# Half of a dense product moved into the encoder steps, the rest of it ahead of the mixing streams, with attention scores one tile ahead

## The chip, the cores and the metric

The kernel runs on one core of one Trainium2 chip. The time is the device time in microseconds (us) of the slowest core, here of the only one. It is one program with one launch. The engines are named as in the profile: PE (TensorE), DVE (VectorE), ACT (ScalarE), POOL (GpSimd) and SP (the queue that issues most transfers).

## The reference, cut to what matters

A batch of 1024 rows `r_x` (2048 wide) goes through two encoders (real and imaginary), a complex attention over four positions, a mixing of the four positions, a measurement, and three dense layers. The first of these takes the tower's output and `r_x` itself:

```python
def enc(W1, b1, g, be, W2, b2):
    h = gelu(_ln(x @ W1.T + b1, g, be))              # 2048 -> 2048
    return (h @ W2.T + b2).reshape(B, 4, 512)
sr, si = enc(er...), enc(ei...)
qr, qi = sr @ Wq_r.T, si @ Wq_i.T                    # k and v the same way
ar = qr.kr + qi.ki ;  ai = qi.kr - qr.ki             # per row and head, 4 x 4
w  = softmax(sqrt(ar**2 + ai**2 + 1e-8) * HD**-0.5)
out_r, out_i = w @ vr, w @ vi
attn_r, attn_i = out_r @ Wo_r.T, out_i @ Wo_i.T
R = attn_r @ int_Wr - attn_i @ int_Wi                # per position; I alike
...                                                  # cosines, norm, measurement -> z
h = relu(concatenate([z, r_x]) @ W_top1 + b_top1)    # 2560 -> 512
y = relu(h @ W_top2 + b_top2) @ W_top3
```

"The dense product" below is the part `r_x @ W_top1[512:]`: 16 chunks of 128 input columns for each half of the batch.

## The kernel before, in words

**Precision.** Each 32-bit product is three PE products (`three()`, lines 1383 to 1385): high by high, high by low and low by high. ACT rounds a loaded chunk (`raw`) to its high part (`high()`, L969), and the low part is either made by POOL (`low()`, L715) or, for weights seen before, loaded from a scratch in DRAM by a transfer that ACT's queue issues (L967). A chunk of weights or of x is 128x512. Against four 128-row tiles it is 12 matmuls. Chunks pass through a ring of four buffers (`raw`, `w_hi`, `w_lo`); a buffer is free again when PE has used it (`chunk_used`), and SP reloads `raw` when ACT has read it (`reload()`, L331).

**Stages.** The batch is worked in two halves of 512 rows (four tiles of 128). `encoder_step(t)` runs four times (half 0 real, half 0 imaginary, half 1 real, half 1 imaginary). A step does the first layer (four column blocks m, 64 chunks, PSUM banks 0 and 1 in turn), then the layer norm of its hidden rows on DVE, transposes on PE (`turn_hidden`, L1408), GELU on ACT, the low part on DVE (L1874), the second layer (64 chunks) and the q, k and v products (L1903 evicts them through `stage` to `qkv_scratch`). I call the point between the last block of the first layer and the first product of the second layer **the joint**.

**Attention.** It is done by DVE and POOL while PE works on something else. For the second half, a tile's scores come in four groups of heads (`late_scores(tile, g)`, L1771 to L1783, real and imaginary together, the purely real part was done before), then magnitude and softmax (`late_magnitude`, `late_weights`, L1792 to L1826, with two functions of ACT, L991 and L993), and then the values weighted: 16 groups of tile and heads, 11 on POOL (`late_value`, L791 to L797) and five on DVE (`OWN`, `own()`, L1935 and L1937). The results go to `att_scratch`.

**Mixing.** `streams(half)` has four streams n = 0 to 3, one for each position. A stream turns the attention output (32 transposes), multiplies by `wo` (two products of 48 matmuls) and by `int_w` (four products of 48 matmuls), and its R and I go to `ri_scratch`. DVE makes the low parts at three places of a stream (L1687 x8, L1689 x4, L1689 x4) and subtracts into `rstage` (L1965). Between these stand the three "pieces" of `attention(n)`. All engines follow a fixed order written out in the code; nothing is scheduled at run time, and each engine stops at the first wait that is not met.

**Where the dense product stands before.** All 16 chunks of half 0 come between `streams(0)` and `streams(1)` (`dense(0)`); in that stretch DVE does its five own value groups and POOL its last ones. All 16 chunks of half 1 stand in the last-but-one stage (`cosines`), six ahead of its 16 blocks and ten inside them (`AHEAD_DENSE = 6`), followed by four tail chunks. In these steps the weights `top1` come with a loaded low part, x with a low part by POOL.

**The start of `streams(1)`** needs all of the second half's attention: ACT waits for the stores of POOL's and DVE's values, issues `at_load(1, 0)` (L1123), then does `magnitudes(0, 0)` (L1191 to L1195, of a transfer that SP issues then), and only then the stream's highs and copies.

## Time and profile before

| | |
|---|---|
| three runs | 3122.13, 3128.09, 3131.91 us; median 3128.09 us |
| the profiled execution | 3133.36 us, its span 3131.6 us |
| PE busy | 2922.2 us (93% of the span), 12768 matmuls |
| DVE, ACT, POOL busy | 1424.7 (45%), 957.6 (31%), 1435.4 us (46%) |
| mean granted clock of PE | 0.971 |
| encoder steps | 0 to 2045.9 us |
| `streams(0)` | 2051.2 to 2375.9 us |
| `dense(0)` | 2375.9 to 2472.4 us |
| `streams(1)` | 2472.4 to 2777.5 us |
| cosines, tails | to the end |

Shares of the span by slice of 1/40 (a digit is tenths): PE is at 8 and 9 nearly everywhere and falls to 7 in slices 30 and 31, which are 2349 to 2427 us, `dense(0)`. Idle time of another engine costs nothing by itself; what PE waits for is what counts, and how long it then runs at the lower of its two clocks.

### The profile page before, as it was taken

What the parts mean: (1) busy time and instruction counts of PE and PEld (TensorE: products, weight loads), DVE (VectorE), ACT (ScalarE), POOL (GpSimd) and SP (SyncE); (2) the same over time, 40 slices, a digit from 0 to 9 for tenths busy, and PEclk for the clock granted to TensorE, in tenths of its full rate; (3) what the DMA queues carried; (4) which work ended last, traced back from release to release, by engine and by line L of the source; (5) the groups of instructions that cost most, each with busy time, mean ns of one, the idle gap of its engine ahead of it and who ended that gap; (6) DMA issues with size and microseconds to landing.
All of it is one profiled execution on the core that took longest, in us unless ns stands there. A gap on an engine that the chain in (4) does not pass through costs nothing.

```text
span 3131.6 us, 36584 instructions
## 1 busy us (share of the span) xinstructions
PE 2922.2 (93%) x12768; PEld 2369.2 (76%) x12768; DVE 1424.7 (45%) x1650; ACT 957.6 (31%) x1550; POOL 1435.4 (46%) x1342
## 2 busy tenths in 40 slices
PE   8989999989999898999999999988897789989998
PEld 7878887878888777888777788867775577766676
DVE  0130021122012276612166668778887577747515
ACT  3243312334310325330122531022332434434224
POOL 7545524645535207555103647308888244444200
PEclk9999999999999999999999999999998899999899
DMA  8767756877764877775677687777766755454131
GB/s 269 241 198 241 229 188 210 269 226 213 240 208 148 267 222 213 240 209 168 216 234 219 200 255 238 219 245 241 246 201 200 257 187 189 161 155 144 51 94 41
DMA packets 439521, 641.32 MB, mean 205 GB/s; under 512 B 42049, under 2 KB 168001, under 8 KB 438850
## 3 DMA queue, kind: packets, MB, share of 16 engines
q1 hardware_dynamic: 325088, 425.82, 44.1%
q10 hardware_dynamic: 108290, 197.11, 19.4%
q0 software_dynamic: 5984, 16.32, 1.9%
q8 instruction: 93, 1.52, 0.2%
q14 instruction: 66, 0.54, 0.1%
HBM read 462.39 MB, written 176.72 MB: 204 GB/s over the span
## 4 chain that ended last, share of the span: by engine, by line
PE 67%; POOL 9%; DMA 8%; issue 6%; DVE 6%; SPq 2%; ACT 2%; ACTq 0%; POOLq 0%; DVEq 0%
PE ps L1383 21%; PE ps L1385 21%; PE ps L1384 21%; DMA raw<-enc_w 2%; POOL pv L791 2%; DMA w_lo<-late_lo_scratch 2%; DMA raw<-xs 2%; POOL pv L795 2%; POOL w_lo L715 1%; DVE prod L1723 1%; DMA qk<-qkv_scratch 1%; PE ps L1408 1%; POOL a_lo L715 1%; DVE dots L1727 1%; POOL strength L820 1%
## 5 line engine op out<-in xcount | busy, mean ns | idle before, releaser
L969 ACT ACTIVATE w_hi<-raw 128x512 fp32r<-128x512 f32 x780 | 484.6, 630 | 1386.2 <-PE ps L1385 1014.1
L1383 PE MATMUL ps<-w_hi,a_hi 128*128 128x512 f32 x1568 | 619.3, 395 | 47.1 <-DMA w_lo<-enc_lo_scratch 14.2
L1383 PE MATMUL ps<-a_hi,w_hi 128*128 128x512 f32 x1456 | 585.0, 402 | 55.5 <-DVE a_lo L1687 23.4
L1384 PE MATMUL ps<-w_lo,a_hi 128*128 128x512 f32 x1568 | 615.1, 392 | 0.0
L1385 PE MATMUL ps<-w_hi,a_lo 128*128 128x512 f32 x1568 | 615.0, 392 | 0.0
L715 POOL TENSOR_TENSOR w_lo<-raw,w_hi 128x512 fp32r<-128x512 f32 x312 | 409.6, 1315 | 366.4 <-ACT w_hi L969 364.7
L1385 PE MATMUL ps<-a_hi,w_lo 128*128 128x512 f32 x1456 | 575.8, 395 | 0.0
L1384 PE MATMUL ps<-a_lo,w_hi 128*128 128x512 f32 x1456 | 575.5, 395 | 0.0
L1383 PEld LDWEIGHTS ps<-w_hi,a_hi 128*128 128x128 f32 x1568 | 297.5, 190 | 123.3 <-issue 37.4
L1383 PEld LDWEIGHTS ps<-a_hi,w_hi 128*128 128x128 f32 x1456 | 279.1, 192 | 121.0 <-issue 47.6
L1385 PEld LDWEIGHTS ps<-w_hi,a_lo 128*128 128x128 f32 x1568 | 297.1, 189 | 62.7
L1384 PEld LDWEIGHTS ps<-w_lo,a_hi 128*128 128x128 f32 x1568 | 297.6, 190 | 61.1
L791 POOL TENSOR_TENSOR pv<-sm,vv 128x512 f32<-128x512 f32 x128 | 148.9, 1164 | 402.6 <-DVE sm L1819 313.5
L1385 PEld LDWEIGHTS ps<-a_hi,w_lo 128*128 128x128 f32 x1456 | 278.5, 191 | 60.0
L1384 PEld LDWEIGHTS ps<-a_lo,w_hi 128*128 128x128 f32 x1456 | 278.9, 192 | 57.6 <-issue 1.0
L1383 PE MATMUL ps<-w_hi,s_hi 128*128 128x512 f32 x768 | 298.8, 389 | 0.0
L1384 PE MATMUL ps<-w_lo,s_hi 128*128 128x512 f32 x768 | 298.8, 389 | 0.0
L1385 PE MATMUL ps<-w_hi,s_lo 128*128 128x512 f32 x768 | 298.7, 389 | 0.0
L1903 DVE TENSOR_TENSOR stage<-ps,rows 128x512 f32<-128x512 f32 x192 | 119.2, 683 | 317.4 <-PE ps L1385 310.8
L1842 DVE TENSOR_TENSOR hid<-ps,rows 128x512 f32<-128x512 f32 x64 | 39.7, 683 | 457.1 <-PE ps L1385 457.1
L795 POOL TENSOR_TENSOR pv<-pv 128x256 f32<-128x256 f32 x216 | 201.4, 932 | 16.9
L1689 DVE SCALAR_TENSOR_TENSOR s_lo<-ps,cols,s_hi 128x512 fp32r<-128x512 f32 x64 | 43.6, 744 | 340.4 <-ACT s_hi L980 340.4
(176 smaller groups left out, 3466.5 us busy)
## 6 DMA issues: line engine op xcount, KB each, us to landing
raw<-enc_w SPq DMA_DIRECT2D x560, 256.0 KB, 3.6
enc_lo_scratch<-w_lo SPq DMA_DIRECT2D x280, 256.0 KB, 3.6
w_lo<-enc_lo_scratch ACTq DMA_DIRECT2D x280, 256.0 KB, 3.4
qkv_scratch<-stage ACTq DMA_DIRECT2D x192, 256.0 KB, 2.6
w_lo<-late_lo_scratch ACTq DMA_DIRECT2D x184, 256.0 KB, 3.2
qk<-qkv_scratch SPq DMA_DIRECT2D x156, 256.0 KB, 5.6
raw<-xs SPq DMA_DIRECT2D x96, 256.0 KB, 3.9
late_lo_scratch<-pre_lo SPq DMA_DIRECT2D x72, 256.0 KB, 3.5
```

Source lines behind the costliest of these rows:

```text
L715: pool.tensor_tensor(lo, raw[:, j, 0:width], hi.bitcast(F32), ALU.subtract)\
L791: pool.tensor_tensor(pv[:, :].rearrange("p (a d) -> p a d", d=HD), weights[:, :, None].broadcast_to([P, 8, HD]), v[:, c].rearrange("p m (h ...
L795: pool.tensor_tensor(pv2[:, :], pv[:, 0:2 * P], pv[:, 2 * P:4 * P], ALU.add).then_inc(pv_step, 1)
L820: pool.indirect_dma_start(strength[:, b, f, :], None, tables[f], bass.IndirectOffsetOnAxis(ap=ids_sb[:, N * b + f:N * b + f + 1].bitcast(U ...
L969: act.activation(dst, raw[:, j, 0:width], ACT.Identity).then_inc(hi_done, 1)
L1383: pe.matmul(out, lh, rh, start=start, stop=False)
L1384: pe.matmul(out, lh, rl, start=False, stop=False)
L1385: return pe.matmul(out, ll, rh, start=False, stop=stop)
L1408: last = pe.transpose(bank(s, b)[:, i * P:(i + 1) * P], src, ident[:, :])
L1689: ins = dve.scalar_tensor_tensor(out=lo, in0=bank(s, b), scalar=bias, in1=hi.bitcast(F32), op0=ALU.add, op1=ALU.subtract)
L1842: dve.tensor_tensor(hid[:, b, m * 512:(m + 1) * 512], bank(s, b), rows[:, m * 512:(m + 1) * 512], ALU.add).then_inc(bank_free[s], 1)
L1903: dve.tensor_tensor(stage[:, b, :], bank(s, b), rows[:, D * w:D * (w + 1)], ALU.add).then_inc(bank_free[s], 1)
```

## The change

It does five things together.

1. Each encoder step takes four chunks of the dense product (`KD = 4`) after its first layer, with x as it lies in `a_hi` and `a_lo`, in PSUM banks 0. The imaginary steps read the x chunks in another order (`chunk_k`), so that `a_hi[0..3]` holds chunks 4 to 7 there. DVE evicts the partial sum through `stage` to a new scratch; the imaginary step loads the real one's partial and adds it. So chunks 0 to 7 of each half are done in the encoder steps.
2. Chunks 8 to 15 of half 0 (`DK = 8`) stand ahead of `streams(0)` (`first_dense`).
3. Chunks 8 to 15 of half 1 stand in `cosines`, four ahead and four inside; the tail chunks start at block 8.
4. The last two groups of scores of tile 0 and its weights are done ahead of the streams, and stream n carries the scores of tile n + 1.
5. POOL takes 12 groups of values (tiles 0 to 2), DVE the four of tile 3: three as pieces of the last stream, one behind it.

```diff
+DK = KX // 2
-OWN = [(0, 3), (1, 3), (2, 3), (3, 3), (3, 2)]
-POOL_VALUES = 11
+OWN = [(3, 0), (3, 1), (3, 2), (3, 3)]
+POOL_VALUES = 12
-AHEAD_DENSE = 6
+AHEAD_DENSE = 4
+TAIL_AT = 8
...
+            dense_quads(0, 0, 1)
...
             for b in range(BT):
-                sp.wait_ge(stored[b], 16 * STEPS * 3 * N + 16)
+                sp.wait_ge(stored[b], 16 * STEPS * UNITS_STEP + 16)
             mix_qk(0, 3)
-            late_v(0, 0)
-            late_v(0, 1)
+            late_v(0)
+            late_v(1)
+            dense_quads(0, 2, 4)
+            top_load(0)
+            mix_qk(1, 0)
+            mix_quads(0, 0, (0,))
+            mix_qk(1, 1)
...
@@ PE, encoder_step, behind the first layer
+                banks(0, f0 + 8)
+                for k in range(KD):
+                    split(c0 + (2 * KX + 3 * KH + k), 4 * KH + k, k)
+                    weight_stationary(0, a_hi[:, k, :], a_lo[:, k, :], k, k == 0, k == KD - 1)\
+                        .then_inc(chunk_used, 1)
...
@@ PE, order of the stages
+            first_dense()
             streams(0)
-            dense(0)
             streams(1)
...
@@ DVE, encoder_step, behind normalise(0, b)
+                dve.wait_ge(chunk_used, u0 + (4 * KH + KD))
+                if t % 2:
+                    dve.wait_ge(part_loaded, 64 * (t // 2) + 64)
+                for b in range(BT):
+                    dve.wait_ge(stored[b], 16 * t * UNITS_STEP + 16)
+                    if t % 2:
+                        ins = dve.tensor_tensor(stage[:, b, :], bank(0, b), stage[:, b, :], ALU.add)
+                    else:
+                        ins = dve.tensor_copy(stage[:, b, :], bank(0, b))
+                    ins.then_inc(bank_free[0], 1)
...
@@ DVE, the streams of half 0
-            for n in range(N):
-                stream(0, n, attention(n))
-                if n < N - 1:
-                    late_scores(n + 1, 1)
-            for k in range(len(OWN)):
-                own(k)
-            dense(0)
+            late_scores(0, 2)
+            late_scores(0, 3)
+            late_weights(0)
+            dense(0)
+            for n in range(N - 1):
+                stream(0, n, attention(n))
+                late_weights(n + 1)
+            stream(0, N - 1, (lambda: own(0), lambda: own(1), lambda: own(2)))
+            own(3)
...
@@ ACT, ahead of the streams of half 0
+            dense_highs(0, 1, DK // 2)
+            softmax(BT)
             for n in range(N):
-                stream(0, n, n + BT, last=n == N - 1)
-            dense_highs(0, 0, 7)
+                stream(0, n, n + BT + 1 if n < N - 1 else None, last=n == N - 1)
```

How the instructions stand, engine by engine. PE at the joint, before: the last matmuls of the first layer (`w_hi` of `a_hi`), then the transposes of the hidden rows.

```order
L1383 MATMUL ps<-w_hi,a_hi 128x512
L1384 MATMUL ps<-w_lo,a_hi 128x512
L1385 MATMUL ps<-w_hi,a_lo 128x512
L1440 ISA
L1441 REGISTER_ALU
L1408 MATMUL ps<-ident,hid 128x128 x4
```

PE at the joint in the changed kernel, where the same lines have other numbers (L1401 to L1403 are the three products, L1426 the transposes):

```order
L1401 MATMUL ps<-a_hi,w_hi 128x512
L1402 MATMUL ps<-a_lo,w_hi 128x512
L1403 MATMUL ps<-a_hi,w_lo 128x512
L1464 ISA
L1465 REGISTER_ALU
L1426 MATMUL ps<-ident,hid 128x128 x4
```

The last matmuls ahead of the transposes are now those of the dense product (x moving against `top1`); 48 of them stand between the first layer and the transposes.

DVE around the end of the first stream, before (`qk` and `dots` are scores, `sm`, `mx` and `wts` softmax and weights, `rstage` the stream's result):

```order
L1779 TENSOR_TENSOR prod<-qk 128x1024
L1783 TENSOR_REDUCE dots<-prod 128x16
L1804 TENSOR_REDUCE mx<-sm 128x32
L1805 TENSOR_TENSOR sm<-sm,mx 128x128
L1807 TENSOR_REDUCE mx<-sm 128x32
L1808 RECIPROCAL mx<-mx 128x32
L1826 TENSOR_TENSOR wts<-sm,mx 128x128
L1965 TENSOR_TENSOR rstage<-rstage,ps 128x512 x4
L1771 TENSOR_TENSOR qk_63<-qk_63 128x512
```

And in the changed kernel, at the same place:

```order
L2000 TENSOR_TENSOR rstage<-rstage,ps 128x512 x4
L1820 TENSOR_TENSOR sm<-dots_r,dots 128x128
L1821 TENSOR_TENSOR sm<-dots,dots_r 128x128
L1822 TENSOR_TENSOR sm<-sm,dots 128x128
L1823 TENSOR_TENSOR sm<-sm 128x128
L1824 TENSOR_TENSOR sm<-sm 128x128
L1825 SCALAR_TENSOR_TENSOR sm<-sm 128x128
L1832 TENSOR_REDUCE mx<-sm 128x32
L1833 TENSOR_TENSOR sm<-sm,mx 128x128
L1835 TENSOR_REDUCE mx<-sm 128x32
L1836 RECIPROCAL mx<-mx 128x32
L1852 TENSOR_TENSOR wts<-sm,mx 128x128
```

The weights have moved behind `rstage`, where a group of scores stood; the next row is the low parts of the next stream (`a_lo`, x8). Two groups of scores now stand ahead of `rstage` in each of the first three streams.

DVE behind the last stream of half 0, before: the end of the softmax, `rstage`, then the 40 rows of the five own value groups (a multiply `prod` and a sum `ao` in turn).

```order
L1808 RECIPROCAL mx<-mx 128x32
L1826 TENSOR_TENSOR wts<-sm,mx 128x128
L1965 TENSOR_TENSOR rstage<-rstage,ps 128x512 x4
L1935 TENSOR_TENSOR prod<-wts,vv_0_59 128x1024
L1937 TENSOR_REDUCE ao_0_61<-prod 128x256
```

In the changed kernel, inside the last stream:

```order
L1970 TENSOR_TENSOR prod<-wts,vv_0_59 128x1024
L1972 TENSOR_REDUCE ao_0_61<-prod 128x256
L1717 SCALAR_TENSOR_TENSOR a_lo<-ps,mcols,a_hi 128x512 x4
L1970 TENSOR_TENSOR prod<-wts,vv_1_60 128x1024
L1972 TENSOR_REDUCE ao_1_62<-prod 128x256
```

The own groups of tile 3 have moved in between the low parts of the last stream; only the fourth stands behind `rstage`.

## Rows read from the trace of the kernel before

**Rows 1.** Busy time by stage: window, length, engines with counts, clock, DMA, GB/s.

```profile
2045.90:2375.90 330.00, 293.15 (x1280) 239.69 (x1280) 264.99 (x274) 100.16 (x172) 224.17 (x238) 0.95 0.73 228
...
2375.90:2472.40 96.50, 55.41 (x193) 41.77 (x192) 60.75 (x40) 28.43 (x45) 53.02 (x44) 0.80 0.84 265
```

**Rows 2.** What PE waited for at the joints: total us, times, longest.

```profile
PE ps L1408 <- DVE hid L1862: 34.0, 4, 8.5
```

**Rows 3.** PE at a joint: start, length, engine, line, operation, [idle before, releaser].

```profile
195.56 3.58 PE L1408 MATMUL ps<-ident,hid 128*128 128x128 f32 x16 [8.50 <-DVE hid L1862]
...
199.06 0.49 PE L1383 MATMUL ps<-a_hi,w_hi 128*128 128x512 f32 x1
```

**Rows 4.** DVE at the same joint.

```profile
187.09 2.48 DVE L1842 TENSOR_TENSOR hid<-ps,rows 128x512 f32<-128x512 f32 x4 [38.66 <-PE ps L1385]
...
198.23 0.69 DVE L1874 TENSOR_TENSOR a_lo<-gf,a_hi 128x512 fp32r<-128x512 f32 x1 [1.89 <-ACT a_hi L1065]
```

**Rows 5.** Windows behind a joint, and in a full stretch.

```profile
192.00:199.00 7.00, 3.44 (x16) 3.27 (x16) 4.57 (x14) 4.03 (x7) 0.00 (x0) 0.51 0.55 189
...
300.00:400.00 100.00, 100.00 (x443) 82.84 (x442) 7.94 (x12) 29.66 (x49) 52.75 (x41) 1.00 0.77 236
```

**Rows 6.** PE starting again after waits of different lengths.

```profile
2417.99 0.77 PE L1383 MATMUL ps<-w_hi 128*128 128x512 f32 x1 [4.81 <-POOL w_lo L715]
...
2440.94 0.47 PE L1383 MATMUL ps<-w_hi 128*128 128x512 f32 x1 [2.24 <-POOL w_lo L715]
...
2550.47 0.60 PE L1383 MATMUL ps<-a_hi,w_hi 128*128 128x512 f32 x1 [3.28 <-DVE a_lo L1687]
```

**Rows 7.** PE: first turn and first product, first half; first product, second half.

```profile
2051.23 5.25 PE L1408 MATMUL ps<-ident,at_in 128*128 128x128 f32 x26 [5.34 <-DMA at_in<-att_scratch]
...
2059.46 0.79 PE L1383 MATMUL ps<-a_hi,w_hi 128*128 128x512 f32 x1 [2.32 <-DMA w_lo<-late_lo_scratch]
...
2477.50 0.49 PE L1383 MATMUL ps<-a_hi,w_hi 128*128 128x512 f32 x1
```

**Rows 8.** DVE: low parts in a stream; magnitude and weights of the last tile.

```profile
2222.41 4.87 DVE L1687 TENSOR_TENSOR a_lo<-ps,a_hi 128x512 fp32r<-128x512 f32 x8
...
2241.42 2.72 DVE L1689 SCALAR_TENSOR_TENSOR a_lo<-ps,mcols,a_hi 128x512 fp32r<-128x512 f32 x4
...
2258.00 2.72 DVE L1689 SCALAR_TENSOR_TENSOR a_lo<-ps,mcols,a_hi 128x512 fp32r<-128x512 f32 x4
...
2342.86 1.07 DVE L1792 TENSOR_TENSOR sm<-dots_r,dots 128x128 f32<-128x128 f32 x1
...
2350.47 0.90 DVE L1826 TENSOR_TENSOR wts<-sm,mx 128x128 f32<-128x128 f32 x1
```

**Rows 9.** DVE: the first and the last of the 40 rows of own values.

```profile
2367.49 1.22 DVE L1935 TENSOR_TENSOR prod<-wts,vv 128x1024 f32<-128x1024 f32 x1
...
2433.02 2.03 DVE L1937 TENSOR_REDUCE ao<-prod 128x256 f32<-128x1024 f32 x1
```

**Rows 10.** POOL: starts of two value groups, two groups apart.

```profile
2201.01 1.05 POOL L791 TENSOR_TENSOR pv<-wts,vv_b 128x512 f32<-128x512 f32 x1 [8.92 <-DVE wts L1826]
...
2251.38 1.05 POOL L791 TENSOR_TENSOR pv<-wts,vv_b 128x512 f32<-128x512 f32 x1 [0.17 <-POOL ao L797]
```

**Rows 11.** Before the second half: last store of values; ACT at the end of magnitudes.

```profile
2443.66 0.98 SPq L567 DMA_DIRECT2D att_scratch<-ao  x2
...
2465.27 1.06 ACT L1195 ACTIVATE yq<-mm 128x1024 f32<-128x1024 f32 x1
```

**Rows 12.** PE in cosines: a dense step, sums of blocks 1, 10 and 11.

```profile
2800.85 0.79 PE L1383 MATMUL ps<-w_hi 128*128 128x512 f32 x1 [4.49 <-DMA w_lo<-late_lo_scratch]
...
2825.47 1.96 PE L1558 MATMUL ps<-uz,sblock 128*128 128x512 f32 x4 [3.52 <-issue]
...
2903.36 1.88 PE L1558 MATMUL ps<-uz,sblock 128*128 128x512 f32 x4
...
2912.69 1.88 PE L1558 MATMUL ps<-uz,sblock 128*128 128x512 f32 x4
```

340 lines of the change are left out of this document (171 added, 169 removed).

## The prediction, made before the changed kernel was timed

> **What bounds the kernel now.** I read the shares of the span first, then PE's waits, then the stretches by window, then each stretch in order of time. In a full stretch PE starts 443 matmuls in 100 us, 0.226 us each, and nothing else matters there [rows 5]. So the question at each part of the change is how long PE stands. Three places are touched. At the four joints PE waits 8.5 us for DVE's normalised rows [rows 2, 3]. Between `streams(0)` and `streams(1)` PE works 55.4 of 96.5 us, at a mean granted clock of 0.80 [rows 1]. And in `streams(0)` DVE is busy 265 of 330 us and POOL 224, beside a PE that also waits [rows 1]: the attention of the second half is a chain on DVE nearly as long as the streams are. A matmul taken from one place and put in another is worth nothing by itself; what counts is whether it lies where PE stood.
>
> **The joints.** Before, the first layer ends at 195.56 - 8.50 = 187.06 and the second layer's first product starts at 199.06: 12.0 us [rows 3]. After, PE fills the wait with 48 matmuls, 48 x 0.226 = 10.8 us, longer than the 8.5 us, so the transposes follow at once. But DVE now has the eviction of four banks behind that product, 2.5 us as for `hid` [rows 4], then two normalisations (I take 0.5 each), then the first `a_lo`, 0.7 [rows 4], with 0.5 for what passes between the engines: 4.2 us from the end of the dense product to the next product. So 10.8 + 4.2 = 15.0 against 12.0: +3.0 a joint, +12 in all, while 192 of 384 dense matmuls are done. Bounds: +1 a joint if the evictions lie beside the transposes and only the GELU counts (the `a_lo` waited 1.9 for ACT [rows 4]), +10.8 if the wait stays as it was. The stores of the partial (four of 256 KB a step) and their loads hide beside a second layer in which PE never waits; with that cover gone they would cost some 4 us a step.
>
> The clock is the second term here. After the 8.5 us wait it is granted at 0.51, that is mostly the lower level, 1.2 GHz, until about 199, and the 16 transposes take 3.6 us [rows 3, 5]. That disappears with the wait. A wait of some 2 us is left behind the transposes. After 2.24 us of waiting, the next matmul took 0.47 us, after 3.28 us 0.60 and after 4.81 us 0.77 [rows 6]. I take no drop at 2.3 us. The Trainium skill (TensorE: Matmul & The Clock Gate, "A second HAM failure mode: psum-queue depth-cycling") says that short idle times between groups of matmuls can make the clock swing between its levels. By it, the joints would drop again; the rows neither show nor exclude that at this length, and it is a rival below.
>
> **From the end of step 3 to the second half.** The end of step 3 is E = 2051.23 - 5.34 = 2045.9; the first product of the second half starts at 2477.50, E + 431.6 [rows 7]. After:
> - The first dense step needs a low part from DRAM. Before, the first product waited for one until 2059.46, E + 13.6 [rows 7]; it is now issued some 1 to 3 us sooner: E + 11.
> - Eight dense steps. In the undisturbed part of `dense(0)` six steps (72 matmuls) took 2440.94 - 2417.99 = 22.95 us, 3.8 each [rows 6]: 30.6. Bounds 2.7 (12 x 0.226) and 6.0 (96.5 / 16 [rows 1]).
> - DVE's eviction, 2.5, and some 3 for the tile's softmax, which ACT can do only behind its last dense highs and DVE does ahead of the eviction: first turn at E + 47, against E + 5.3.
> - From here DVE is the chain. It reaches its third set of low parts in the first stream after 5 (turn and copy) + 4.9 + 14.1 + 2.7 + 14.1 = 41 us. 14.1 is a group of scores beside POOL: 2241.42 - 2222.41 - 4.87; the next is 2258.00 - 2241.42 - 2.72 = 13.9 [rows 8].
> - From one third set to the next: 2.7 + two groups 28.2 + `rstage` 2.5 + weights 8.5 (2350.47 + 0.90 - 2342.86 [rows 8]) + 4 until ACT's copies of the next turn (ACT does the softmax ahead of them) + 4.9 + 14.1 + 2.7 + 14.1 = 81.7. Twice: 163.4. It needs one stream of PE in the same time, 288 x 0.226 = 65 and the turns, so PE waits.
> - Into the last stream the two groups are own values. Five groups took 2433.02 + 2.03 - 2367.49 = 67.6, 13.5 each [rows 9], so 80.5.
> - Then PE's two products before `rstage` (96 x 0.226 = 21.7, with its start 22.5), `rstage` 2.5, the fourth own group 13.5: 38.5.
> - The handover: the last store was issued at 2443.66, magnitudes ended at 2465.27 + 1.06, 22.7 later [rows 11]; before, dense steps lay beside it and now nothing does. Then ACT's highs and copies, DVE's first low part, 4.5: 27.2.
>
> Sum: 47 + 41 + 163.4 + 80.5 + 38.5 + 27.2 = 397.6 against 431.6: **-34**. POOL isn't late: a value group takes (2251.38 - 2201.01) / 2 = 25.2 us [rows 10], twelve 302, from E + 43 to E + 345, while DVE ends at E + 370. Bounds for the stretch: -65 if the scores run as without POOL and the head is fed at once, -5 if the dense steps go at 6.0 and each handover slips by 4.
>
> **The cosines.** Two steps fewer ahead of the blocks. From 2800.85 to 2825.47, 24.6 us, five steps and two sums of 1.4 pass, 4.4 a step [rows 12]: -8.7. From block 1 to block 10 a block takes (2903.36 - 2825.47) / 9 = 8.65; block 10, with no step beside it but with DVE's eviction of 2.5, takes 2912.69 - 2903.36 = 9.3, so 6.8 without [rows 12]. Six more blocks are without a step: 6 x 1.85 = -11. Together **-20** (bounds -8.7, if DVE's own chain in a block is no shorter than the block, and -25, the whole of the 96 matmuls and the stall). The block loads and `top_load(1)` move nothing, DMA is at half load there.
>
> **The sum.** +12 - 34 - 20 = -42 us, on the profiled execution's own 3133.4 us: 3091.4. The median of the runs is 5.3 below that execution, so the forecast is **3087 us**.
>
> **Rivals.**
> (a) The clock falls at the joints after all, and in the head of the mixing. Nine matmuls at the lower level after a wait cost 9 x 0.2 = 1.8; four joints 7, the head's steps 3: 3097. For it: 0.60 after only 3.28 us [rows 6]. Against: 0.47 after 2.24.
> (b) The head starves. SP's order puts the second pair of dense quads behind the wait for the last q/k/v stores, two loads of scores and four of values. At 6.0 a step [rows 1] it is 8 x 2.2 = 18 more, less what DVE did meanwhile: about +15, 3102.
> (c) The joint keeps its wait: the four dense chunks come late, or the hidden rows do, since DVE, not PE, sets them. Then PE does 10.8 more at each joint and gains nothing: +31 instead of +12, and with some of (b) 3118. Against it: chunks of the first layer are loaded ahead as before, in the same ring. This is also the case in which the change doesn't do what it says.
> (d) Slower. The chain on DVE in `streams(0)` is what decides: 14 groups of scores, 4 of values, weights behind `rstage` so that ACT's softmax stands ahead of its copies. If every DVE operation is lengthened by POOL, which now works beside it without a pause from E + 43 (two rows apart, a group of scores has taken 14.1 and 13.9 [rows 8]), the chain of 323 us must grow by 13%, 42 us, for the gain to be gone; a group of scores would then take 16. At 17, 3139. For it: the overlap is now complete. Against: those two rows already are with POOL busy.
>
> **How the numbers follow.** Forecast as summed, 0.50; (a) 0.15; (b) 0.17; (c) 0.10; (d) 0.08. A change within 0.3% (9.4 us, about what a measurement of this kernel can tell from none) is 3118.7 to 3137.5. Faster: 0.50 + 0.15 + 0.17 + a third of (c) = 0.85; the rest of (c) and a part of (d) within: 0.09; slower 0.06. The likeliest case alone spans 3070 to 3105. The range goes from 3062, where half of the low bound of the stretch comes true, to 3115, which takes in (a) and (b) and leaves (c) and (d) out.
>
> **What would show it.** In the changed profile: PE's wait for `hid` of 34.0 us is gone, and a wait of about 2 us behind each set of transposes is there; 15.0 us from the first layer's end to the second layer's first product. First turn near E + 47, streams 80 to 82 us apart, POOL's last value 25 us before DVE's last own group, and PE idle for 40 to 50 us ahead of the second half, waited for by ACT's copies behind `magnitudes`. The clock low behind that wait. Blocks 4 to 7 and 12 to 14 of the cosines at 6 to 7 us. It is wrong if PE still waits 8 us at a joint, if a group of scores takes 16 us or more, or if POOL ends behind DVE.

## The result, and the profile after

The changed kernel takes **3083.4 us** (median of four runs, 3073.5 to 3088.9) against 3128.0: a ratio of **0.9853, 95% interval 0.9833 to 0.9874**, faster by 1.5%. The forecast was 3087 us, the range 3062 to 3115. Two later series, each with its own runs of the kernel before, gave 0.9869 (0.9854 to 0.9884) and 0.9847 (0.9825 to 0.9870). The profiled execution took 3083.1 us, its span 3081.3, against 3133.4 and 3131.6.

The page of the changed kernel, its shares of the span in 40 slices (tenths of a slice, then PE's granted clock):

```profile
PE   8999999999999999999989999988999799988998
DVE  0131021104012167551226655887999686766515
PEclk9999999999999999999999999999999899999999
```

The two digits of 7 that PE had in slices 30 and 31 have become one, in slice 31. DVE and POOL are as busy as before (1418.8 and 1436.7 us): the gain is not less work, but where it lies. PE's waits in the changed kernel (total us, times, longest):

```profile
PE ps L1401 <- DMA w_lo<-late_lo_scratch: 34.8, 12, 14.0
PE ps L1401 <- DVE a_lo L1715: 25.3, 9, 4.6
PE ps L1426 <- DMA at_in<-att_scratch: 21.8, 1, 21.8
PE ps L1401 <- DVE a_lo L1911: 12.0, 4, 3.7
```

The 34.0 us for `hid` [rows 2] are gone. The last row is what stands at the joints instead (`a_lo` is the low part that DVE makes). The third row is the handover to the second half, one wait.

The same stages by window (window, length, PE, PE loads, DVE, ACT, POOL with counts, clock, DMA share, GB/s), from the end of step 3 to the end of the first half's streams, and from there to the first transposes of the second half:

```profile
2065.53:2423.57 358.04, 315.40 (x1376) 258.37 (x1376) 310.11 (x302) 109.16 (x188) 286.45 (x296) 0.94 0.78 245
2423.57:2445.34 21.77, 0.00 (x1) 0.00 (x1) 4.57 (x3) 6.25 (x8) 2.34 (x1) 0.61 0.92 264
```

Against [rows 1]: the 96.5 us in which PE worked 55 have become 21.8 in which it does nothing, and the stretch ahead, with the eight dense steps, has grown by 28 us. DVE is now busy for 310 of 358 us, POOL for 286.

By stage, with E the end of step 3, the profiled executions differ by:

| stretch | before | after | difference | forecast |
|---|---|---|---|---|
| start to E | 2045.9 | 2065.5 | +19.6 | +12 |
| E to the first product of the second half | 431.6 | 386.4 | -45.2 | -34 |
| from there to the first transposes of `sup` (streams 1) | 302.2 | 304.0 | +1.8 | 0 |
| from there to the first product of the tails (cosines) | 189.0 | 163.6 | -25.4 | -20 |
| tails | | | -1.1 | 0 |
| sum | | | -50.3 | -42 |

**The joint.** PE, then DVE, at the joint of step 0 and at that of step 2 in the changed kernel (start, length, engine, line, [idle before, releaser]):

```profile
200.05 1.91 PE L1426 MATMUL ps<-ident,hid 128*128 128x128 f32 x16
204.37 0.49 PE L1401 MATMUL ps<-a_hi,w_hi 128*128 128x512 f32 x1 [2.41 <-DVE a_lo L1911]
...
1229.59 0.49 PE L1401 MATMUL ps<-a_hi,w_hi 128*128 128x512 f32 x1 [3.41 <-DVE a_lo L1911]
```

```profile
200.25 2.48 DVE L1902 COPY stage<-ps 128x512 f32<-128x512 f32 x4 [2.56 <-PE ps L1403]
202.65 0.99 DVE L1888 TENSOR_SCALAR hid<-hid,ln 128x512 f32<-128x512 f32 x2
203.56 0.68 DVE L1911 TENSOR_TENSOR a_lo<-gf,a_hi 128x512 fp32r<-128x512 f32 x1
...
1224.47 2.48 DVE L1902 COPY stage<-ps 128x512 f32<-128x512 f32 x4 [1.83 <-PE ps L1403]
1226.87 1.64 DVE L1888 TENSOR_SCALAR hid<-hid,ln 128x512 f32<-128x512 f32 x2
1228.42 0.94 DVE L1911 TENSOR_TENSOR a_lo<-gf,a_hi 128x512 fp32r<-128x512 f32 x1
```

The chain is eviction, two normalisations, low part, as forecast. From the first layer's end to the second layer's first product it takes 15.04 us in steps 0 and 1 (forecast 15.0) and 16.05 and 16.71 in steps 2 and 3. There POOL works on attention values beside it (no run took POOL away at this place), and the two normalisations take 1.64 and 1.94 us instead of 0.99, the low part 0.94 instead of 0.68. The transposes take 1.91 us, against 3.58 [rows 3]. In all the joints cost 14.7 us more, not 12.

**The handover**, in the changed kernel: DVE's result and the end of the last own group; SP's stores and unit loads; ACT; PE.

```profile
2426.32 1.88 DVE L1972 TENSOR_REDUCE ao<-prod 128x256 f32<-128x1024 f32 x1
...
2428.23 0.99 SPq L583 DMA_DIRECT2D att_scratch<-ao  x2
...
2431.91 2.83 SPq L591 DMA_DIRECT2D rl<-ri_scratch  x4
...
2434.16 1.93 ACTq L1144 DMA_DIRECT2D at_in<-att_scratch  x2
2439.99 2.00 ACT L1211 ACTIVATE mm<-rl 128x1024 f32<-128x1024 f32 x2 [14.31 <-DMA rl<-ri_scratch]
...
2445.61 1.06 ACT L1215 ACTIVATE yq<-mm 128x1024 f32<-128x1024 f32 x1
...
2448.66 1.55 ACT L990 ACTIVATE a_hi<-ps 128x512 fp32r<-128x512 f32 x3
...
2445.34 5.39 PE L1426 MATMUL ps<-ident,at_in 128*128 128x128 f32 x32 [21.77 <-DMA at_in<-att_scratch]
2451.97 0.49 PE L1401 MATMUL ps<-a_hi,w_hi 128*128 128x512 f32 x1 [1.24 <-DVE a_lo L1715]
```

A unit is the mixed values of one tile and half of the columns: `rl` are its R and I, `mm` and `yq` its magnitudes. Two legs end here within 3.3 us of each other. One goes from the last own group over its store and the load `at_in` to the transposes (2445.34). The other goes from `rstage` over its store, the unit loads `rl` and ACT's magnitudes (to 2446.67), behind which ACT still makes four highs of weights, to the copies `a_hi` (2448.66). The waits table names only the first.

**The cosines** in the changed kernel: sums of blocks 7 to 10 (no step stands between the first two, a tail step between the others).

```profile
2840.89 1.95 PE L1586 MATMUL ps<-uz,sblock 128*128 128x512 f32 x4
2847.37 1.95 PE L1586 MATMUL ps<-uz,sblock 128*128 128x512 f32 x4 [0.17 <-issue]
2856.29 1.88 PE L1586 MATMUL ps<-uz,sblock 128*128 128x512 f32 x4
2865.13 1.88 PE L1586 MATMUL ps<-uz,sblock 128*128 128x512 f32 x4
```

A block without a step takes 6.2 to 6.8 us, 6.4 in the mean, one with a step 8.85: a step inside costs 2.5 us where I had 1.85. Block 4, with no step but with DVE's eviction, takes 7.6 us here and 9.3 in the two other profiled executions, not 6 to 7.

### The profile page after: what moved, and what is told of

The parts are those of the page before. It is cut to its first block, busy times and chain, and to the rows that moved or that the text cites. A ratio compares the mean times of both kernels' runs of the same rounds, so it can differ in the third digit from the quotient of the medians.

```text
span 3081.3 us, 36425 instructions
## 1 busy us (share of the span) xinstructions
PE 2905.7 (94%) x12768; PEld 2360.1 (77%) x12768; DVE 1418.8 (46%) x1658; ACT 942.8 (31%) x1526; POOL 1436.7 (47%) x1350
## 3 DMA queue, kind: packets, MB, share of 16 engines
q10 hardware_dynamic: 110594, 201.31, 19.6%
## 4 chain that ended last, share of the span: by engine, by line
PE 64%; POOL 12%; DMA 8%; issue 6%; DVE 5%; SPq 2%; ACT 2%; ACTq 1%; POOLq 0%; DVEq 0%
PE ps L1401 20%; PE ps L1403 20%; PE ps L1402 20%; POOL pv L808 3%; POOL pv L812 3%; DMA raw<-enc_w 3%; DVE prod L1751 1%; DMA qk<-qkv_scratch 1%; DMA w_lo<-enc_lo_scratch 1%; POOL w_lo L732 1%; DVE dots L1755 1%; POOL strength L838 1%; DMA raw<-xs 1%; DMA w_lo<-late_lo_scratch 1%; PE ps L1608 1%
## 5 line engine op out<-in xcount | busy, mean ns | idle before, releaser
L981 ACT ACTIVATE w_hi<-raw 128x512 fp32r<-128x512 f32 x764 | 475.2, 630 | 1395.2 <-PE ps L1403 1123.5
L1401 PE MATMUL ps<-a_hi,w_hi 128*128 128x512 f32 x1520 | 611.8, 402 | 56.2 <-DVE a_lo L1715 21.9
L1401 PE MATMUL ps<-w_hi,a_hi 128*128 128x512 f32 x1568 | 616.8, 393 | 41.3 <-POOL w_lo L732 15.3
L732 POOL TENSOR_TENSOR w_lo<-raw,w_hi 128x512 fp32r<-128x512 f32 x304 | 394.9, 1301 | 475.8 <-ACT w_hi L981 475.4
L1403 PE MATMUL ps<-w_hi,a_lo 128*128 128x512 f32 x1568 | 612.8, 391 | 0.0
L1403 PE MATMUL ps<-a_hi,w_lo 128*128 128x512 f32 x1520 | 601.5, 396 | 0.0
L1402 PE MATMUL ps<-a_lo,w_hi 128*128 128x512 f32 x1520 | 601.2, 396 | 0.0
L1401 PEld LDWEIGHTS ps<-a_hi,w_hi 128*128 128x128 f32 x1520 | 291.3, 192 | 124.8 <-issue 40.1
L1401 PEld LDWEIGHTS ps<-w_hi,a_hi 128*128 128x128 f32 x1568 | 296.0, 189 | 114.3 <-issue 27.5
L1403 PEld LDWEIGHTS ps<-w_hi,a_lo 128*128 128x128 f32 x1568 | 296.2, 189 | 62.1
L1403 PEld LDWEIGHTS ps<-a_hi,w_lo 128*128 128x128 f32 x1520 | 291.2, 192 | 63.0
L1402 PEld LDWEIGHTS ps<-a_lo,w_hi 128*128 128x128 f32 x1520 | 291.9, 192 | 60.2 <-issue 1.0
L1401 PE MATMUL ps<-w_hi,s_hi 128*128 128x512 f32 x768 | 298.9, 389 | 0.0
L1403 PE MATMUL ps<-w_hi,s_lo 128*128 128x512 f32 x768 | 298.7, 389 | 0.0
L812 POOL TENSOR_TENSOR pv<-pv 128x256 f32<-128x256 f32 x224 | 218.2, 974 | 17.6
```

The source lines that it names most:

```text
L732: pool.tensor_tensor(lo, raw[:, j, 0:width], hi.bitcast(F32), ALU.subtract)\
L812: pool.tensor_tensor(pv2[:, :], pv[:, 0:2 * P], pv[:, 2 * P:4 * P], ALU.add).then_inc(pv_step, 1)
L981: act.activation(dst, raw[:, j, 0:width], ACT.Identity).then_inc(hi_done, 1)
L1401: pe.matmul(out, lh, rh, start=start, stop=False)
L1402: pe.matmul(out, lh, rl, start=False, stop=False)
L1403: return pe.matmul(out, ll, rh, start=False, stop=stop)
```

## The experiments

The times of one series share runs of the kernel before, so ratios are compared. A ratio is the median time over that of the kernel before, with its 95% interval. "First product" is that of the second half, counted from E. The changed kernel has it, in three profiled executions, at 386.4, 384.6 and 383.8 us.

**1. Two normalisations ahead of the eviction** (e1_norm_first)

```diff
                 for b in range(BT):
                     normalise(0, b)
+                normalise(1, 0)
+                normalise(1, 1)
 
                 dve.wait_ge(chunk_used, u0 + (4 * KH + KD))
...
-                        for i in (2 * k, 2 * k + 1):
+                        for i in (2 * k, 2 * k + 1) if k else ():
```

> Edit: in every encoder step two of the normalisations that stand between the eviction of the dense partial and the first low part are put ahead of that eviction, into the 1.8 to 2.9 us in which DVE waits for the dense product. Nothing else moves. Theory A: behind the dense product the joint is set by DVE's chain, eviction 2.5, two normalisations (0.99, 0.99, 1.64, 1.94 us at the four joints), first low part 0.7 to 0.9. Then PE's waits behind the 16 transposes, 2.41, 2.42, 3.41, 3.71 us, fall by just those durations to about 1.4, 1.4, 1.8, 1.8, and the time falls by 5.5 us, to about 3078. Rival B: ScalarE's GELU of the first transposed chunk sets the wait, and DVE only comes last by a little: the waits stay within 0.3 us and the time stays at 3083. Rival C: the second layer is itself held by DVE's low parts, so what PE gains at the first product it loses at one of the next: the first wait falls, the time does not.

Measured: 3076.3 us, ratio **0.9830 (0.9808 to 0.9853)**. PE at the joints of steps 0 and 2 in this run:

```profile
203.33 0.49 PE L1401 MATMUL ps<-a_hi,w_hi 128*128 128x512 f32 x1 [1.72 <-DVE a_lo L1913]
...
1225.78 0.49 PE L1401 MATMUL ps<-a_hi,w_hi 128*128 128x512 f32 x1 [1.76 <-DVE a_lo L1913]
```

The four waits are 1.72, 1.73, 1.76, 1.60, in place of 2.41, 2.42, 3.41, 3.71: 5.1 us less. In steps 2 and 3 the whole of the normalisations went, as A says; in steps 0 and 1 only 0.7 of 0.99, so there a floor of some 1.7 us is reached that is not theirs. In the two later profiled kernels with this edit (experiment 9) the waits in steps 2 and 3 are 1.92 and 1.90, and 2.47 and 2.35. C is not borne out: E came sooner. E lay at 2057.3, 2057.1 and 2053.3 us in the three profiled kernels with this edit, and at 2062.4 in the mean of the ten profiled kernels without it (2058.9 to 2067.4). The times alone do not show the gain, since this interval overlaps with that of the changed kernel.

The edit also does something for PE's clock that its theories had not named. Behind the 40 joint waits of the ten profiled kernels without it (2.41 to 4.04 us) 18 of the first matmuls took 0.62 to 0.79 us, at the lower level at least in part; behind the 12 waits of the three with it (1.60 to 2.47 us) none did, all took 0.49.

**2. The fourth own group ahead of `rstage`** (e2_own3_first). `own_last` is `own(2)` and then `own(3)`.

```diff
-            stream(0, N - 1, (lambda: own(0), lambda: own(1), lambda: own(2)))
-            own(3)
+            stream(0, N - 1, (lambda: own(0), lambda: own(1), own_last))
...
             own_out(2)
-            store_ri(0, N - 1)
-            own_out(3)
             late_out(POOL_VALUES - 1)
+            own_out(3)
+            store_ri(0, N - 1)
```

> Edit: in the last stream of the first half DVE does its fourth own value group ahead of the subtraction of the streams' result (rstage), where it waits 8.97 us for PE, and not behind it; SyncE stores that group ahead of rstage. Theory A: the start of the second half hangs on the last store of attention values. The own group then ends at about 2417 instead of 2428.2, and POOL's last group (about 2418.5) becomes the last: the first product of the second half comes 9 to 10 us earlier (386 us after the end of step 3 becomes about 377) and the time falls to about 3074. Rival B: what the second half waits for is the last stream or its stores (rstage comes some 4 us later now, and the unit loads and magnitudes behind it): the gain is under 3 us, 3081 or more, or a loss of up to 4. Rival C: three transfers fall together and share the queues: a gain of about 6.

Measured: 3081.2 us, ratio 0.9851 (0.9828 to 0.9874), the same as the changed kernel. PE and ACT at the handover in this run:

```profile
2434.06 6.61 PE L1426 MATMUL ps<-ident,at_in 128*128 128x128 f32 x32 [12.44 <-DMA at_in<-att_scratch]
2451.68 0.79 PE L1401 MATMUL ps<-a_hi,w_hi 128*128 128x512 f32 x1 [11.00 <-DVE a_lo L1715]
...
2439.69 2.00 ACT L1211 ACTIVATE mm<-rl 128x1024 f32<-128x1024 f32 x2 [15.97 <-DMA rl<-ri_scratch]
```

PE's wait for the attention is 9.3 us shorter (the transposes come at E + 373.6, against 379.8, 377.8 and 377.5), and the first product is not earlier, E + 391.2: the second leg decides, through ACT's order, in which the copies of the transposes stand behind the magnitudes (experiment 5 moves them). Its start, the landing of `rl`, is E + 379.2 here against E + 374.5, since `rstage` now stands behind the own group. B holds; A had looked at one leg only.

**3. All own groups behind the last stream** (e3_own_behind): that part of the change undone. The edit replaces the three pieces of the last stream by nothing, with `own(0)` to `own(3)` behind it, and moves their stores and loads behind the stream on SP.

> Edit: one part of the change undone. DVE's four own value groups all stand behind the last stream of the first half, none beside it; the rest (POOL's twelve groups, the scores one tile ahead, the dense product ahead of the streams) stays. Theory A, as in the prediction: an own group costs its whole 13.3 us when PE stands behind it, and little when it lies beside a stream. The last stream ends some 5 to 10 us earlier than with them, and then four groups follow, 53 us, of which only one stood there before: +40 less 5 to 10, so about +30 to +35, 3113 to 3118. Rival B: DVE's chain is what sets the streams' length, so that a group beside a stream costs as much as one behind it: +0 to +10. Rival C: swapping of the two buffers with their loads and stores comes on top, as each group behind the stream waits for a store and a load of its own: +50 or more.

Measured: 3124.4 us, ratio **0.9981 (0.9963 to 0.9999)**. DVE in the last stream of this run, then the end of its last own group; PE behind it:

```profile
2372.72 2.73 DVE L1716 SCALAR_TENSOR_TENSOR a_lo<-ps,mcols,a_hi 128x512 fp32r<-128x512 f32 x4 [12.28 <-ACT a_hi L991]
2383.60 2.73 DVE L1716 SCALAR_TENSOR_TENSOR a_lo<-ps,mcols,a_hi 128x512 fp32r<-128x512 f32 x4 [8.15 <-ACT a_hi L991]
2414.62 2.48 DVE L1999 TENSOR_TENSOR rstage<-rstage,ps 128x512 f32<-128x512 f32 x4 [28.30 <-PE ps L1402]
...
2466.21 1.88 DVE L1971 TENSOR_REDUCE ao<-prod 128x256 f32<-128x1024 f32 x1
...
2479.68 3.67 PE L1425 MATMUL ps<-ident,at_in 128*128 128x128 f32 x16 [54.21 <-DMA at_in<-att_scratch]
```

PE's part of that stream, from its transposes behind `rstage` to its end, is 72.4 us (2353.03 to 2425.47) with DVE idle for 48.7 us in it, and was 72.5 (2351.10 to 2423.57) with three own groups in the same idle time. So the three groups cost PE nothing there. Behind the stream they cost all: first product at E + 429.5, 43 to 46 us later than in the changed kernel. Without this one placement the ratio is 0.998, so nearly the whole gain hangs on it. That is said with the rest of the change in place: in the kernel before, PE had dense steps to do beside the own groups, and here it has nothing (54.21 us). A is right in kind; it took 5 to 10 us off for a shorter stream that does not get shorter.

**4. POOL's values nearly empty** (e4_pool_light). The multiplication and first sum of the twelve groups work on 8 columns, so their values are left out.

> Edit: a part of the computation is left out: in the twelve value groups of the second half GpSimd's multiplication (128x512) and first sum (128x256) are done on 8 columns only; order, waits, loads and stores stay. Theory A: DVE's score groups are slowed by GpSimd working beside them (14.1 us with, 11.3 us without it in the trace of before), and DVE's chain sets the pitch of the four streams of the first half. Then a score group falls to about 11.3 us, the pitch of the streams from 79 us to the length of PE's own work, about 70, and the end of the first half comes 25 to 35 us earlier: about 3050. Rival B: PE or the transfers set the pitch; DVE's groups shorten but the pitch stays at 79 within 2 us and only the end (POOL's last group) can move: 3078 to 3083. Rival C: the groups do not shorten at all, so the 14.1 us are not from GpSimd.

Measured: 3072.3 us, ratio 0.9822 (0.9798 to 0.9846). DVE in 2190 to 2340 us, by operation (busy us, mean ns of one, idle before), first the changed kernel:

```profile
L1807 DVE TENSOR_TENSOR prod<-qk 128x1024 f32<-128x1024 f32 x32 | 52.7, 1646 | 1.1
L1811 DVE TENSOR_REDUCE dots<-prod 128x16 f32<-128x1024 f32 x32 | 39.0, 1220 | 1.1
L1717 DVE SCALAR_TENSOR_TENSOR a_lo<-ps,mcols,a_hi 128x512 fp32r<-128x512 f32 x16 | 10.9, 742 | 0.4 <-ACT a_hi L992 0.4
L1715 DVE TENSOR_TENSOR a_lo<-ps,a_hi 128x512 fp32r<-128x512 f32 x16 | 9.7, 680 | 7.0 <-ACT a_hi L990 7.0
```

and this run:

```profile
L1816 DVE TENSOR_TENSOR prod<-qk 128x1024 f32<-128x1024 f32 x32 | 39.8, 1244 | 1.1
L1820 DVE TENSOR_REDUCE dots<-prod 128x16 f32<-128x1024 f32 x32 | 39.0, 1220 | 1.1
L1726 DVE SCALAR_TENSOR_TENSOR a_lo<-ps,mcols,a_hi 128x512 fp32r<-128x512 f32 x16 | 10.9, 741 | 1.0 <-ACT a_hi L1001 1.0
L1724 DVE TENSOR_TENSOR a_lo<-ps,a_hi 128x512 fp32r<-128x512 f32 x15 | 9.2, 681 | 15.8 <-ACT a_hi L999 15.8
L2009 DVE TENSOR_TENSOR rstage<-rstage,ps 128x512 f32<-128x512 f32 x8 | 5.0, 682 | 7.1 <-PE ps L1412 7.1
```

The multiply falls from 1646 to 1244 ns in the mean; the reduce, 1220, and the low parts that read PSUM, 742 and 680, don't move. That agrees with what the Trainium skill says (SBUF — State Buffer, "Who interferes with whom"): a DVE operation with two inputs in SBUF contends with GpSimd's reads, a `tensor_reduce` does not, nor does one with at most one SBUF input outside the two-port modes. The page calls the ports that the two engines share an exclusive lock; here single multiplies of the changed kernel take from 1.23 to 2.07 us, and their mean is a third longer than without POOL's multiplications.

But DVE's freed time turns into idle time (15.8 and 7.1 us in two streams, against 7.0 and next to none), and a stream gets only as short as PE lets it: from the first transposes of the second stream to those of the third 75.6 us against 79.8 (80.2 and 79.8 in the other two executions of the changed kernel), of the third to the fourth 75.6 against 78.9 (76.2 and 75.9). First product at E + 376.1, 8 to 10 sooner than in the changed kernel. So DVE sets the pitch, by 0 to 5 us a stream; PE's own 75.6 lies right below it. A's 70 for PE's own work was too low, and its 25 to 35 us with it.

**5. Late magnitudes, with experiment 2** (e6_mag_late), beside the changed kernel again (e5_after_again)

```diff
@@ ACT, behind at_load(1, 0)
-            magnitudes(0, 0)
             for n in range(N):
-                stream(1, n, units=True, last=n == N - 1)
+                stream(1, n, units=True, last=n == N - 1, lead=n == 0)
...
                     stream_highs(c + 1)
+                    if lead and c == 0:
+                        magnitudes(0, 0)
+                        magnitudes(1, 1)
```

On DVE `zeros(0, 0)` moves from ahead of the stream into its first piece.

> No edit: the changed kernel itself, run beside the others of this call, so that they have a time of it from the same chip and hour. Every theory: ratio to the kernel before 0.985, within 0.2%.

> Edit: the fourth own group ahead of rstage, as in the run with that alone, and besides ScalarE's squares and reciprocal roots of the first unit, with DVE's zeros of it, no longer stand between the loads of the attention values and the copies of the first transposes, but behind the second quad of weights of the first stream of the second half. The run with the own group alone showed the transposes 9.3 us earlier (PE waited 12.44 us for at_in instead of 21.77), then a new wait of 11.00 us for a_lo, and no gain. Theory A: that new wait is only the order on ScalarE, whose copies stood behind magnitudes that wait for the unit loads and so for rstage. Then it falls to about 1.6 us, the first product of the second half comes about 377 us after the end of step 3 instead of 386, and the time falls by 9 us against the changed kernel, to a ratio of about 0.982. Rival B: the magnitudes and zeros are only late elsewhere: they now delay the weights and low parts of the first stream of the second half, which grows by the 7 to 10 us that the handover gains: ratio 0.985. Rival C: copies wait for something else (the raw weights, the clock after the idle time): the wait stays near 11 us.

Measured: the changed kernel 0.9869 (0.9854 to 0.9884), the edit 0.9894 (0.9876 to 0.9913), 9.5 us slower by the medians; the intervals just touch, so the trace has to decide. The first product does come at E + 374.6, 10 us sooner. Then PE waits in its first stream (this run):

```profile
2455.14 0.80 PE L1403 MATMUL ps<-a_hi,w_hi 128*128 128x512 f32 x1 [5.44 <-DMA w_lo<-late_lo_scratch]
...
2479.77 0.79 PE L1403 MATMUL ps<-w_hi,a_hi 128*128 128x512 f32 x1 [11.87 <-DVE a_lo L1719]
```

and from the first product of that stream to that of the next it needs 95.4 us, not 73.0. B, and more than B: 10 gained, 22 lost. The two waits are 17.3 us of it; behind them 8 and 14 matmuls run at the lower clock level, 0.63 us each and not 0.39.

**6. The same with SP and ACT in another order** (e9_handover): the second raw quad is issued ahead of the unit loads, the second magnitudes stand behind the stream's last copies. Beside it the changed kernel (e11_after_third).

> Edit: as the run before it with the late magnitudes, but SyncE issues the second quad of weights of the first stream of the second half ahead of the unit loads, and the second unit's magnitudes stand behind the low copies of the stream, no longer beside the first unit's. In the trace of the run before, the transposes came at 2432.20 and the first product some 10 us earlier than in the changed kernel, counted from the end of step 3; then PE waited 5.44 us for a low part whose raw quad SyncE had issued at 2433.99, behind four unit loads, and that landed at 2447, and 11.87 us for an a_lo whose copies stood behind both units' magnitudes. Theory A: these two waits are all that ate the gain; without them the handover is worth 9 us: ratio about 0.983 against 0.986 for the changed kernel. Rival B: the unit loads themselves (they wait for rstage) are the second leg of the handover, and the units' work on DVE and GpSimd, now later, makes the first stream of the second half longer in any order: within 3 us of the changed kernel. Rival C: the queues are full at this place (attention loads, unit loads, a quad), and the raw quad lands late wherever it is issued: slower than the changed kernel by 3 to 6.

> No edit: the changed kernel again, for a comparison on the same chip. Every theory: ratio to the kernel before 0.986, within 0.2%; the end of step 3 lies within 2059 to 2068 us, as in the runs so far, by what the loads at the starts of steps 2 and 3 do.

Measured: 0.9905 (0.9882 to 0.9928) against 0.9847 (0.9825 to 0.9870). PE, ACT and DVE in the first stream of the second half of this run:

```profile
2455.08 0.80 PE L1405 MATMUL ps<-a_hi,w_hi 128*128 128x512 f32 x1 [4.89 <-DMA w_lo<-late_lo_scratch]
...
2477.03 0.79 PE L1405 MATMUL ps<-w_hi,a_hi 128*128 128x512 f32 x1 [8.82 <-DVE a_lo L1721]
...
2450.59 0.63 ACT L982 ACTIVATE w_hi<-raw 128x512 fp32r<-128x512 f32 x1 [2.08 <-PE ps L1407]
2451.13 1.99 ACT L1216 ACTIVATE mm<-rl 128x1024 f32<-128x1024 f32 x2
...
2457.84 1.23 DVE L2097 TENSOR_TENSOR uu<-mm,yq 128x1024 f32<-128x1024 f32 x1 [16.73 <-ACT yq L1220]
...
2474.08 2.73 DVE L1721 SCALAR_TENSOR_TENSOR a_lo<-ps,mcols,a_hi 128x512 fp32r<-128x512 f32 x4
```

With 92.1 us the stream is 19 longer than 73.0; 8 had been gained ahead of it (E + 376.9 against the mean of 384.9). Two waits, 13.7 us, and the lower clock behind each of them, some 5 us, are what it lost.

The larger wait, 8.82 us for the second low parts: DVE does the unit's cosines ahead of them, 16.2 us of work (2457.84 to 2474.08), and they wait for ACT's magnitudes. The unit's data isn't what holds these: the two loads that they need had landed 11.7 and 12.7 us after their issue, by 2443.3, and the magnitudes start at 2451.13. They stand behind the highs of the second quad of weights, and each of those waits 2.1 to 2.4 us until PE frees a buffer. So it is the place that the edit gave them in ACT's order.

The smaller wait, 4.89 us for a low part, hardly fell (5.44 in the run before), although the raw quad was now issued at 2427.52. It was not the raw quad's: the load of that low part took 13.0 us from issue (2442.06) to landing, and 13.5 us in the run before, where the changed kernel's such loads took 3.5 in the median. From 2425 to 2455 us of this run the DMA engines were busy for 90% and more. That is C's full queues, though not on the transfer that C named. B's figure, within 3 us, and A's gain both missed.

Two orders that this points to were not tried: the magnitudes right behind the copies of the transposes and ahead of the second quad's highs, and on DVE the second low parts ahead of the cosines. Whether the handover can give its 8 to 10 us without a loss behind it stays open.

**7. Two dense steps ahead of the blocks, not four** (e7_ahead2): `AHEAD_DENSE = 2`, with ACT's highs in step.

> Edit: of the eight dense steps of the second half two, not four, stand ahead of the blocks of the cosines; the other six lie one in each of the first six blocks. Theory A, from the trace of the changed kernel: a block with a step takes 8.85 us and one without 6.2 to 6.8, so a step inside costs 2.4; ahead of the blocks it costs PE 2.7 (12 matmuls at 0.226) plus its waits, since PE there has nothing else, so the stretch from the first transposes of the sums to block 0 shrinks by 5.4 and more and the blocks grow by 2 x 2.4 = 4.8: the time stays within 2 us. Rival B: ahead of the blocks the steps only fill PE's waits for the chain to the first block (waits for a_lo 3.4 us, for a low part 3 us, at block 0 3.6 us): taking two out shortens nothing and the blocks cost 4.8: slower by 5. Rival C: the stretch ahead is held by transfers (steps wait for their low parts, 3 us each), and moving two of them inside gains 3 to 5 us.

Measured: 0.9857 (0.9840 to 0.9873), 0.9869 for the changed kernel in the same series; the intervals overlap. PE, from the turn of `sup` to block 0 in this run:

```profile
2748.14 3.68 PE L1424 MATMUL ps<-ident,sup 128*128 128x128 f32 x32 [2.25 <-ACT rstage L1204]
...
2773.35 2.90 PE L1584 MATMUL ps<-uz,sblock 128*128 128x512 f32 x3 [8.73 <-DVE uz L2150]
```

The stretch ahead shrinks from 28.4, 32.0, 27.5 us (three executions) to 25.2, and ends in a wait of 8.73 for DVE; from block 0 to block 15 it takes 120.7 against 117.6, 117.3, 118.5. The cosines are 163.5 in all, against 163.6, 167.7, 163.6. A's result, by B's mechanism: two of the four steps ahead only fill a wait for DVE.

**8. Dense loads ahead of value loads in the head** (e8_head_sp)

```diff
-            late_v(0)
-            late_v(1)
             dense_quads(0, 2, 4)
+            late_v(0)
+            late_v(1)
```

> Edit: in SyncE's order of the head the loads of the dense chunks 4 to 7 stand ahead of the two pairs of value loads of GpSimd instead of behind them. Theory A: the head's dense steps, 4.0 us each against 2.7 of pure matmuls, are held by the transfers of their chunks (waits of 2.24 and 1.96 us for low parts), and 4 value loads of 256 KB stand ahead of them: the head shrinks by 2 to 4 us, the ratio falls by 0.001. Rival B: the chain raw load, high, low part stored ahead, load of the low part through a ring of four buffers sets the pace, not the order of the queue: no change. Rival C: GpSimd starts its values later by some 2 us and the whole first half ends later: slower by up to 2 us.

Measured: 0.9854 (0.9836 to 0.9871). First turn at E + 48.4; 48.6, 49.5 and 50.7 in the changed kernel. The wait for the first low part is 13.6 us here and 14.0, 13.6 and 13.7 there. At most 2 us, not to be told from none.

**9. Both edits, and the best kernel.** The joint's edit with that of experiment 6 (e10_all), and the joint's edit with that of experiment 7 (e12_norm_ahead2).

> Edit: the edit of the run e9_handover together with the two normalisations ahead of the eviction at the joints. Theory A: they lie in different parts of the span and add up: the joints are worth 5 us by their waits (7 to 9 by the time of that run alone), the handover what the run beside this one shows: 14 us in all, a ratio of about 0.981. Rival B (the handover gains nothing): 0.984.

> Edit: the two normalisations ahead of the eviction at the joints, and two dense steps instead of four ahead of the blocks of the cosines; nothing at the handover. Theory A: the joints are worth the 5 to 9 us that they were twice (ratio 0.983 alone, and 0.9874 against 0.9905 beside the handover's edit), and the move of the two steps nothing to 3 us, because what the stretch ahead of the blocks gives, the blocks take: ratio 0.981 to 0.983. Rival B: the 6 us by which the median with two steps ahead lay under the changed kernel were real, and add up with the joints: ratio 0.980 or less.

Measured: e10_all 0.9874 (0.9853 to 0.9895), beside 0.9905 without the joint's edit: 7 us gained by the medians (3090.0 against 3097.3; the intervals overlap), and its loss at the handover kept. Both theories had a lower ratio, since neither had that loss. The last one 3072.3 us, ratio **0.9815 (0.9802 to 0.9829)**, the fastest of all, 13 us under the changed kernel by the mean of its three ratios, 0.9856. Whether the two steps have a share in it beside the joints' 7, the intervals do not tell.

## Why the prediction came out

The time was right, at 3083.4 for 3087. Its terms were less so, and that they add up so well is in part luck. The profiled executions differ by 50.3 us for 42: 7.6 more were lost up to E than forecast, and 15.9 more gained behind it. And the profiled execution of before was 5.3 us above its median, that of the changed kernel at its median (3083.1), so that the medians differ by only 44.6. Two figures do not follow from the working as it stands: 3091.4 less 5.3 is 3086, and half of the way to the low bound of the stretch would be 3071, not 3062. Rival (c) would by the bound of +10.8 a joint cost +43 in place of +12, 31 more, where it says "+31 instead of +12".

- **The joints**, mechanism right: the 8.5 us wait for `hid` gone, the transposes at full clock, a wait behind them, 15.04 us for 15.0 in steps 0 and 1. The step that failed is "two normalisations (I take 0.5 each)" in steps 2 and 3, where they took 0.8 and 1.0 beside POOL, and the low part 0.94 for 0.7: +14.7 instead of +12. Experiment 1 took those operations out of the chain, and the waits in steps 2 and 3 fell by 1.65 and 2.11 us, as much as they had taken or a little more. The rest of the +19.6 belongs to this one execution: in the two others of the changed kernel E lies 14.0 and 13.0 us later than before, and their joints cost 14.1 and 13.8. By the end of step 0's first layer the first profile is already 2.9 us behind those two. All of it is measured from a single execution of before.
- **Rival (a)**, the clock at the joints, came true in part, and "I take no drop at 2.3 us" is a step that failed. In the first profile no matmul behind the joints' waits is slow (0.49 us after 2.41, 2.42, 3.41, 3.71). In the other two of the same kernel two of four waits in steps 2 and 3 end in one of 0.79 (after 3.76 and 3.45), two in 0.49 (after 3.17 both), and the wait of step 0, 2.41 us in each, ends in one of 0.67 and 0.70. Over ten profiled kernels 18 of 40 are slow (experiment 1), at the prediction's own 1.8 us some 3 us a run. My reading "2.24 us no drop, 3.28 some" [rows 6] treats the length of the wait as the cause; e2_own3_first had 0.79 after 2.41 us at the first joint and 0.49 after 2.41 at the second. The length alone does not decide it.
- **The chain on DVE in the streams**: forecast 81.7 us from one third set of low parts to the next, 78.8 and 78.4 measured (2151.99, 2230.76, 2309.17), and 78.6 into the last. The mis-sized terms are the group of scores, 14.1 in my sum and 4 x (1.646 + 1.220) + 2.1 = 13.6 in the mean (experiment 4 has the rows), four in a stream (-2), and the weights, 8.5 against 7.7. By the first third set 1.5 of the lead was there (E + 86.5 for 88), by the last own group 7.7 (E + 362.7 for 370.4).
- **Rival (b)**, starving in the head, did not come: the eight steps stand between 2079.56 and 2111.32, 31.8 us for 30.6. The first low part was 3 us later than forecast (E + 14.0 for 11): it came no sooner than before. The 3 us for the tile's softmax ahead of the first turn came to nothing, PE waited 2.8 for the eviction alone: first turn at E + 48.6 for 47.
- **The handover**: 27.2 forecast from the last own group to the first product, 23.8 measured (2428.2 to 2451.97). The mis-sized term is the 22.7 from the store's issue to the end of the magnitudes, which took 18.4 (2428.23 to 2446.67); what follows took 5.3 for 4.5. The picture was wrong too. I wrote that PE would be idle for 40 to 50 us, waited for by the copies behind the magnitudes. It was 21.8, waiting for `at_in`, and 1.24 for the low part behind the copies. By my sum PE's last stream ends at E + 354.4 and the first product comes 43 us later; it ended at E + 358.0, and the first product came 28.4 us later, with 5.4 us of transposes in between. I took the magnitudes for a tail of the attention's chain, but they hang on `rstage`, a leg of its own. And POOL ended 9.5 us before DVE's last own group, not 25 (2418.7 against 2428.2): its twelve groups took 309.8 us (2108.9 to 2418.7) for 302, and 12.3 of that were waits for their values to land, which the sum had left out.
- **The cosines**: -25.4 for -20. The stretch ahead of block 0 gave 9.2 (37.6 to 28.4) for 8.7; in another execution of the changed kernel it gave 5.6, so it scatters by 4 us. From block 0 to block 15 it was 13.2 (130.8 to 117.6) for 11: six blocks gave 14.8, 2.5 each for the 1.85 of the sum, blocks 4 and 10 some 1.7, and the first four were 3.3 longer than before. The last 3.1 came behind block 15 (20.7 to 17.6), where the execution of before had matmuls at the lower clock level; that is no work of the change.
- **Rival (d)**, DVE's chain longer by 13%, was the right place with the wrong size: experiment 4 shows that POOL does cost DVE a third on the multiplies of the scores in the mean, but those two rows of before already held it, as the prediction said. A group took 13.6, not 16.
- What carries the gain is the last part of the change: three own groups beside the last stream. Undone, 39 of the 45 us are gone. The half of the dense product in the encoder steps costs 14.7 us at the joints, and what it takes out of the cosines is worth at most the 25; the own groups are what empties the stretch ahead of the second half. Only this last part was undone by a run. What the others are worth by themselves is read from the stretches of the profiles, and no run shows it.

## What to carry to other kernels

When work moves off a path, ask which second leg arrives just behind the first: here the waits table showed only attention, and the edit that shortened attention alone moved nothing, since ACT's copies stood some 3 us behind. And ask what is late in place of that leg: the two edits that took the magnitudes out of it gained 8 to 10 us and lost 19 to 22 behind it, to a low part that landed late and to ACT's new order. Here side work in an engine's idle time beside a busy PE was free (three own groups, 40 us, in 48.7 us of idle time), and the same work behind PE's last product cost its full length. At a short chain between two engines, look for operations in it that depend on nothing new (two normalisations) and put them into the wait ahead of it.

## What was not expected of the hardware

POOL's work slows only some of DVE's operations. Experiment 4 shows it for a multiply of two SBUF operands, 1244 ns in the mean without POOL's multiplications and 1646 with them; a reduce (1220) and what reads PSUM (680, 742) don't move. At the joints a normalisation of 128x512 took 0.50 us in steps 0 and 1 and 0.82 and 0.97 in steps 2 and 3, where POOL works on values, and a low part from two SBUF operands 0.68 and 0.94; that POOL is the cause there is argued, not shown. And matmuls behind waits of 2.41 us came at either clock level in one execution (0.79 and 0.49 us).
